# The rounded high part of c comes by a converting transfer from GpSimd's queue instead of a copy on ScalarE

### What is the reference?

```python
x = _layernorm(x + self_attn(x, bv_q, bv_k, bv_v))
# cross attention: q = x, k = v = ctx; the 256 tokens are its channels, the 2048 features its positions
qh = jnp.einsum('bcn,oc->bon', q, Wq).reshape(b, 8, 64, -1)
kh = jnp.einsum('bcn,oc->bon', k, Wk).reshape(b, 8, 64, -1)
vh = jnp.einsum('bcn,oc->bon', v, Wv).reshape(b, 8, 64, -1)
qh = jax.nn.softmax(qh, axis=-2) * SCALE
kh = jax.nn.softmax(kh, axis=-1)
context = jnp.einsum('bhdn,bhen->bhde', kh, vh)
out = jnp.einsum('bhde,bhdn->bhen', context, qh).reshape(b, 512, -1)
out = jnp.einsum('bcn,oc->bon', out, Wo) + bo[None, :, None]
norm = jnp.maximum(jnp.sqrt(jnp.sum(out * out, axis=1, keepdims=True)), 1e-12)
x = _layernorm(x + out / norm * g * np.sqrt(256))
x = _layernorm(x + lora_experts(x, router_w, A, B))
```

### What was edited?

The copy `c_split_hi` on ScalarE is gone. GpSimd's queue begins a second transfer of the same chunk from DRAM, `c_load_hi`, which writes it converted to fp32r straight into `c_part[HI]`. For the next batch the four transfers are issued in steps 5, 9, 12 and 17 of `linear`, each after a wait for the query product that last reads these columns; the copies stood in steps 6, 9, 13 and 18. The subtraction waits for this transfer and for the load of `raw`, and keeps its place. Each chunk has a semaphore of its own.

```diff
--- before.py
+++ after.py
@@ -209,7 +209,7 @@
         xt_loaded = [sem(f"xt_loaded{k}") for k in range(2)]
         xd_made = sem("xd_made")
         prob_ready = sem("prob_ready")
-        c_hi, c_lo = sem("c_hi"), sem("c_lo")
+        c_hi, c_lo = [sem(f"c_hi{c}") for c in range(CH)], sem("c_lo")
         ct_hi, ct_lo = sem("ct_hi"), sem("ct_lo")
         kmax_step, kmax_ready = sem("kmax_step"), sem("kmax_ready")
         kden_step, krden_ready = sem("kden_step"), sem("krden_ready")
@@ -657,13 +657,6 @@
                 activation(prob[:, h % 2, :, :].rearrange("p a t -> p (a t)"), bank("qk", h)[:, 0:3 * P], ACT.Tanh,
                            scale=2.0 * HD ** -0.5).then_inc(bank_free[bank_of("qk", h)], 1)
 
-            def c_split_hi(i, c):
-                act.wait_ge(*raw_arrived(i, "c", c))
-                if not isinstance(i, int):
-                    act.wait_ge(bank_full[bank_of("q", 4 * c + 3)], use_before(i, "q", 4 * c + 3))
-                activation(c_part[:, HI, :, c * 512:(c + 1) * 512],
-                           raw_slot("c", c).rearrange("p (k n) -> p k n", k=CT_), ACT.Copy).then_inc(c_hi, 1)
-
             def ct_split_hi(i, c):
                 act.wait_ge(*raw_arrived(i, "ct", c))
                 activation(ct_part[:, 4 * c:4 * c + 4, HI, :], raw_slot("ct", c).rearrange("p (k n) -> p k n", k=4),
@@ -759,9 +752,6 @@
                 activation(rest, rest, ACT.Exp, scale=-1.0).then_inc(q_exp, 1)
 
             def linear(i, nxt):
-                ahead = {6: lambda: c_split_hi(nxt, 0),
-                         9: lambda: c_split_hi(nxt, 1), 13: lambda: c_split_hi(nxt, 2),
-                         18: lambda: c_split_hi(nxt, 3)}
                 for s in range(3, NT_ + 5):
                     n = s - 3
                     if 0 <= n < NT_:
@@ -792,8 +782,6 @@
                         for a in range(2):
                             activation(ybuf[:, (2 * q + a) % 4, :], bank("y", q)[:, a * T:(a + 1) * T], ACT.Square,
                                        accum_out=yss[:, q % 2, a:a + 1]).then_inc(y_square, 1)
-                    if nxt is not None and s in ahead:
-                        ahead[s]()
                 if nxt is not None:
                     tanh(nxt, 0)
 
@@ -863,8 +851,6 @@
                 x1_split_hi(i, 2)
 
             def first():
-                for c in range(CH):
-                    c_split_hi(0, c)
                 tanh(0, 0)
 
             def rest(i):
@@ -911,9 +897,15 @@
             nc.gpsimd.memset(minus_half[:], -0.5).then_inc(ident_made, 1)
             pool.wait_ge(ident_made, 2)
 
+            def c_load_hi(i, c):
+
+                nc.gpsimd.dma_start(c_part[:, HI, :, c * 512:(c + 1) * 512],
+                                    ctx[i, c].rearrange("p (k n) -> p k n", k=CT_)).then_inc(c_hi[c], 16)
+
             def c_split_lo(i, c, tiles=range(CT_)):
                 if 0 in tiles:
-                    pool.wait_ge(c_hi, i * CH + c + 1)
+                    pool.wait_ge(c_hi[c], i * 16 + 16)
+                    pool.wait_ge(*raw_arrived(i, "c", c))
                 cols = slice(c * 512, (c + 1) * 512)
                 for t in tiles:
                     tt(c_part[:, LO, t, cols], raw_slot("c", c)[:, t * 512:(t + 1) * 512],
@@ -967,6 +959,10 @@
                         tt(yr[:, q % 2, :], yssm[:], minus_half[:], ALU.pow).then_inc(y_r, 1)
                     if s == 8:
                         x1_split_lo(i, 3)
+                    if nxt is not None and s in (5, 9, 12, 17):
+                        c = (5, 9, 12, 17).index(s)
+                        pool.wait_ge(*full(i, "q", 4 * c + 3))
+                        c_load_hi(nxt, c)
                     if 2 <= s - 1 < NT_:
                         q_normed(i, s - 1)
                     if nxt is not None and s in ahead:
@@ -991,6 +987,8 @@
                 x1_split_lo(i, 2)
 
             def first():
+                for c in range(CH):
+                    c_load_hi(0, c)
                 for c in range(CH):
                     c_split_lo(0, c)
                     if c == 2:
```

### Where does the old version spend its time?

One profiled execution on the slowest core, in us unless ns is written; L12 is line 12 of the kernel. 1 busy time (PEld: TensorE's weight loads), 2 busy tenths in 40 slices (PEclk: granted clock), 3 DMA queues, 4 the chain that ended last, 5 costly groups with the idle time before them and its releaser, 6 DMA issues.

```text
span 2571.5 us, 50331 instructions
## 1 busy us (share of the span) xinstructions
PE 2423.3 (94%) x15300; PEld 2076.0 (81%) x15300; DVE 1968.2 (77%) x4446; ACT 1486.3 (58%) x4754; POOL 1019.4 (40%) x833
## 2 busy tenths in 40 slices
PE   3999999999999999999999999999999999999996
PEld 3887888878888888888878888788888888878785
DVE  6687878778787777878878787787878768778775
ACT  2383754737457374664837547474574746648373
POOL 5162442615426163351624426154261633516241
PEclk8999999999999999999999999999999999999997
DMA  5111121202212111121111212021121111211000
GB/s 199 42 60 40 72 95 67 84 31 77 75 67 91 74 43 58 67 91 75 62 38 74 93 67 86 32 74 75 67 91 74 43 58 67 91 75 64 36 34 34
DMA packets 51404, 176.33 MB, mean 69 GB/s; under 512 B 5024, under 2 KB 5152, under 8 KB 46752
## 3 DMA queue, kind: packets, MB, share of 16 engines
q1 hardware_dynamic: 51104, 172.70, 17.9%
HBM read 139.13 MB, written 33.55 MB: 67 GB/s over the span
## 4 chain that ended last, share of the span: by engine, by line
PE 65%; DVE 15%; ACT 11%; issue 7%; POOL 1%; DMA 0%; ACTq 0%; DVEq 0%; SPq 0%; POOLq 0%
PE bank L354 14%; PE bank L356 13%; PE bank L355 13%; PE bank L365 6%; PE bank L376 6%; PE bank L398 4%; ACT e_buf L753 3%; PE bank L492 2%; PE bank L518 2%; PE bank L548 2%; ACT e_buf L687 1%; DVE e_buf L1262 1%; DVE qmin L1253 1%; DVE xd L1078 1%; DVE t_part L1312 1%
## 5 line engine op out<-in xcount | busy, mean ns | idle before, releaser
L753 ACT ACTIVATE e_buf<-bank,qmin 128x64 f32<-128x64 f32 x1024 | 311.8, 333 | 159.3 <-DVE e_buf L1262 159.3
L354 PE MATMUL bank<-m_part,t_part 128*128 128x256 f32 x1024 | 313.3, 306 | 31.8 <-DVE t_part L1312 31.0
L354 PE MATMUL bank<-ct_part,t_part 128*128 128x256 f32 x1024 | 308.4, 301 | 20.0 <-DVE t_part L1135 19.0
L954 POOL TENSOR_TENSOR e_buf<-e_buf,qrden 128x512 f32<-128x512 f32 x256 | 270.4, 1059 | 127.1 <-DVE qrden L1277 120.0
L355 PE MATMUL bank<-ct_part,t_part 128*128 128x256 f32 x1024 | 289.6, 283 | 0.0
L356 PE MATMUL bank<-ct_part,t_part 128*128 128x256 f32 x1024 | 289.5, 283 | 0.0
L356 PE MATMUL bank<-m_part,t_part 128*128 128x256 f32 x1024 | 289.1, 282 | 0.0
L355 PE MATMUL bank<-m_part,t_part 128*128 128x256 f32 x1024 | 288.8, 282 | 0.0
L1135 DVE TENSOR_TENSOR t_part<-bank,t_part 128x512 fp32r<-128x512 f32 x256 | 172.4, 689 | 117.4 <-ACT t_part L698 115.0
L949 POOL TENSOR_TENSOR rstd<-ve,minus_half 128x2 f32<-128x2 f32 x48 | 33.1, 689 | 576.3 <-DVE ve L1176 576.3
L698 ACT ACTIVATE t_part<-bank 128x512 fp32r<-128x512 f32 x256 | 150.5, 601 | 183.1 <-PE bank L356 161.9
(11 more groups left out here) (153 smaller groups left out, 7173.1 us busy)
## 6 DMA issues: line engine op xcount, KB each, us to landing
xt_buf<-in_xt SPq DMA_DIRECT2D x64, 512.0 KB, 5.4
raw<-in_ctx SPq DMA_DIRECT2D x64, 512.0 KB, 6.1
xa<-in_x SPq DMA_DIRECT2D x64, 512.0 KB, 4.0
raw<-in_ctxt SPq DMA_DIRECT2D x64, 512.0 KB, 3.6
out<-x SPq DMA_DIRECT2D x32, 1024.0 KB, 4.1
vb<-in_bv_v SPq DMA_DIRECT2D x1, 1024.0 KB, 8.2
x<-in_bt SPq DMA_DIRECT2D x1, 1024.0 KB, 8.9
x<-in_art SPq DMA_DIRECT2D x1, 544.0 KB, 8.6
```

The source lines that it names most:

```text
L354: mm(dst, stat(HI), mov(HI), start=first, stop=False)
L753: one = activation(e_buf[:, o + h * LD:o + (h + 1) * LD], bank("q", s)[:, h * LD:(h + 1) * LD], ACT.Exp, bias=qmin[:, s % 2, h:h + 1], sca ...
L954: tt(v, v, qrden[:, n % 2, :].unsqueeze(2).to_broadcast([P, LH, LD]), ALU.mult).then_inc(q_norm, 1)
```

### How long did it take before?

| | before |
|---|---|
| median of 3 runs | 2571.7 us |
| profiled execution, its own time | 2573.21 us |
| its span in the trace | 2571.5 us |
| TensorE (PE) busy | 2423.3 us, 94% |
| VectorE (DVE) busy | 1968.2 us, 77% |
| ScalarE (ACT) busy | 1486.3 us, 58% |
| GpSimd (POOL) busy | 1019.4 us, 40% |
| ScalarE's copies into `c_part` from `raw`, L664 | 64 of 1083 ns |
| moved by DMA | 176.33 MB, mean 69 GB/s |
| mean granted clock of TensorE | 0.989 |

### What did the forecast say?

In the linear stage, about 50 us of each batch's 160 us, matrix work on TensorE was taken to hardly pause. ScalarE's relief, chunk 2's late landing and the issues summed as 2571.7 - 8 + 9 + 2 = 2575 us, range 2555 to 2603 us.

### What happened to the run time?

| | before | after |
|---|---|---|
| median | 2571.9 us (2571.35 to 2572.45, 5 runs) | 2583.4 us (2582.19 to 2583.84, 5 runs) |
| span of the profiled execution | 2571.5 us | 2582.2 us |
| mean granted clock of TensorE | 0.989 | 0.989 |

The account below looks back on a forecast made before the run.

Parts of the forecast that it names:

- The forecast of a slower kernel: Whole kernel: 2575 us from 2571.7 us; chance 0.44 for slower by over 0.2%, 0.2 for within 0.2%.
- a landing of chunk 2 beside other loads: Linear stage: load issued at about 1257.5 lands at 1263 to 1265, subtraction at 1264.23; 0.6 us a batch lost, 9 us.
- The relief of ScalarE: Linear stage: four copies of 1.08 us a batch leave ScalarE; TensorE gains 0.5 us a batch, 8 us in all.
- The landing: Transfers issued on GpSimd take 5 to 7 us to land; for chunk 1, slack of 3 to 4 us absorbs most.
- The issues: GpSimd's four issues take about 1 us a batch, not all on the path; 2 us more in all.
- The way to the other side: Transfers land within 4.5 us, nothing on GpSimd waits; 0.5 to 1 us a batch won, 2560 us; faster had chance 0.36.

### Why was the prediction right, and where its terms were off?

**The main cause.** The kernel became 11.5 us slower because the transfer for chunk 2 (columns 1024 to 1535, step 12) is issued 2.0 us after SyncE starts a burst of three loads of 512 KB and lands 7.4 us after its issue (6.3 to 7.8 us over the batches), where the median of these transfers is 3.9 us. GpSimd waits for it in its own order, by 1.8 to 3.3 us a batch. The root `yr` behind it is late, then ScalarE's `ybuf` and high part of `t_part`, VectorE's low part, and TensorE. With that one transfer issued one step earlier, ahead of the burst, and nothing else changed, the kernel took 2570.2 us instead of 2583.4 us, 2.6 us less than the kernel before beside it. Whether the earlier moment or the quicker landing (3.8 us) did it was not separated; either would have been enough. Of the 11.5 us, 1 to 2 us may belong to the first batch, where the cause is open.

**The forecast of a slower kernel**, 2575 us in a range of 2555 to 2603 us, held the measured 2583.4 us. It was made of 8 us won and 11 us lost. The mechanism was named rightly: a landing of chunk 2 beside other loads, waited for in GpSimd's order, with a root behind it that has no slack. Its size was not: 3 us of net loss were forecast and 11.5 us measured. That the range held says little, since it was 48 us wide and would have held every variant measured here, from 2567.9 to 2583.4 us. Measured, chunk 2's lateness cost 13 to 14 us where 9 us were forecast, and all the rest together gave 2.6 us where 6 us were forecast (8 won, 2 lost on issues).

**The relief of ScalarE, taken as 0.5 us a batch.** The step said that of the four copies only the one in step 6 (chunk 0) stands directly ahead of a wait of TensorE, and that the one in step 13 (chunk 2, at 1263.06 in the trace of before) costs nothing. It was the other way round. With the step 6 copy gone, TensorE's wait there was 0.48 us instead of 0.39 us. The copy in step 13 held up GpSimd's subtraction by 2.16 us and with it a root that came without slack; with chunk 2 by an early transfer the last wait of TensorE in the stage fell from 0.99 to 0.46 us. These 0.5 us a batch are the figure forecast, but by luck: they come from the copy that was taken to cost nothing, and about half of them is lost again elsewhere, some of it by the collision told next. Reading only the wait that stands next to a copy missed the second path over GpSimd.

**Why the step 6 copy gave nothing.** Without the copy GpSimd's subtraction no longer waits for ScalarE. It moves onto VectorE's products `xd`, which come two at a time, and two such pairs then take 2.10 us each instead of 1.06 and 1.43 us. VectorE is now late with `t_part` where ScalarE was before. With chunk 0 copied by ScalarE again (and chunk 2's transfer early) the pairs took 1.07 and 1.51 us, and the kernel took 2567.9 us, 2.3 us less than with chunk 0 by transfer.

**The landing, estimated as 5 to 7 us for every transfer.** For chunk 1, with a median of 3.8 us, it was too long, and GpSimd waited for that transfer in only two of the fifteen rounds, by 0.18 and 0.34 us. For chunk 2 it was too short, with 7.4 us. The estimate did name the other loads beside chunk 2 and the root without slack, but took 0.6 us a batch for them. Measured against an early landing, chunk 2's lateness cost (2583.4 - 2570.2) / 15 = 0.9 us a batch, and the traces of the two kernels give the same 0.9 us between one batch and the next.

The Trainium skill, on the page "DMA: Bandwidth & Descriptors", section "Anatomy of one DMA — SWDGE (gpsimd) path", fits one such transfer as about 2 us plus its bytes over 436 GB/s; by that page 512 KB would take an estimated 3.2 us. The trace has 3.6 us as the shortest and 3.9 us as the median, so a transfer outside the burst is close to it. The 7.4 us in the burst are more than twice this estimate.

**The issues, taken as 2 us in all.** Each takes 0.79 us of GpSimd's stream. The kernel before with four such transfers a batch into a spare tile took 2580.6 us when the third ran in the burst and 2573.7 us, against 2572.9 us of the kernel before, when it ran ahead of it. So issues and traffic as such cost 0.8 us (not told from zero), and their place in time 6.9 us. An issue took 0.62 us there, so the price of the longer ones may be somewhat higher. In that kernel no subtraction needed the new transfers. In the trace with the third in the burst, ScalarE's copy waited in three batches, by 0.52 to 0.95 us, for a load that ran beside it.

**The way to the other side**, 2560 us if all transfers land within 4.5 us, was too hopeful in size: chunk 2 landing in 3.8 us gave 2570.2 us.

### What carries over to other kernels?

A transfer that replaces a copy moves the wait from an engine to a landing, and the landing depends on what else is in flight: before placing it, look in the trace of before at which loads start within some microseconds, and issue it ahead of them, not behind. Ask of a removed copy not only which engine waits right behind it, but what the instruction that it released will now run beside. And price added traffic twice, by the bytes, which here cost 0.8 us with the issues, not clear of noise, and by the loads that it delays.

### What did the runs show of the hardware that was not expected?

VectorE's multiplication by a column (128 x 256 f32, 340 ns at its shortest) is held up by GpSimd's subtraction, which itself takes 1.34 us there and 1.27 to 1.29 us in the later steps. In the trace of after, this is the second multiplication of a pair, beside the subtraction that runs from 1243.70 to 1245.04:

```profile
1243.82 1.38 DVE L1076 TENSOR_SCALAR xd<-xt_buf,dcol 128x256 f32<-128x256 f32 x1
```

It starts 0.12 us after the subtraction and ends 0.16 us after it: it looks held until the subtraction is done, and not slowed in proportion. The kernel before has the same in its pair of 1.43 us, which ends at 1243.09, 0.16 us after GpSimd's normalisation that runs from 1241.84 to 1242.93. GpSimd's spans are rough, so the 0.16 us are too. The Trainium skill, on the page "SBUF — State Buffer", section "Who interferes with whom", states that VectorE in a two-port mode and GpSimd lock each other out for a whole instruction, and counts multiplications of this kind (`tensor_scalar`) among those that can enter such a mode; the trace agrees, with 1.38 us against 0.34 us. No run here shows which mode VectorE was in.

GpSimd's queue issued three transfers back to back at the start (2.34 us for three) and then stood for 7.79 us ahead of the fourth, with no releaser in the trace:

```profile
5.21 2.34 POOL L902 DMA_DIRECT2D c_part<-in_ctx  x3 [0.32 <-POOL minus_half L897]
...
15.34 0.72 POOL L902 DMA_DIRECT2D c_part<-in_ctx  x1 [7.79 <-issue]
```

What it stood for was not tried. The first of the three landed at 15.02 us, 0.3 us ahead of this fourth issue, and in the kernel with chunk 2 one step earlier at 13.84 us, again 0.3 us ahead of the fourth at 14.16: it looks as if a fourth transfer had to wait for the first to land. In the loop, with 5 us or more between two issues, none waited.
